# Softmax weights spread in four products of 192 columns, laid token by token in PSUM

## The chip, the cores and the metric
The kernel runs on all 8 cores of one Trainium2 chip. Every core computes half of one batch row's tokens and exchanges nothing with the others. The metric is the device time of the slowest core, in microseconds (us). The time before is 87.34 us, the median of 3 runs (87.22 to 87.37).

## The reference
`x` is 4 x 1024 x 512 and `cond` 4 x 512. There are 16 heads of 64 channels, so 1024 channels in all.

```
q = x @ WQ + bq;  k = x @ WK + bk;  ak = cond @ WK + bk;  av = cond @ WV + bv
k_shift[l] = (k[l-1], k[l], k[l+1])            # three taps, zero beyond the ends
K = (ak, k_shift);  V = (av, k_shift)          # the keys serve as values
alpha = softmax(q . K / 8)                      # over the 4 entries, per token and head
out = x + (sum over entries of alpha * V) @ WO + bo
```

## The kernel before
A core has 512 tokens in two halves (`h` = 0, 1) of `HALF` = 256. The 1024 channels lie on the partitions in 8 chunks `c` of 128; a chunk holds 8 channels of each of the 16 heads. Tokens run along the free dimension, in single precision or in its `F32R` form. Each product of large matrices is made of three passes (high x high, high x low part, low x high).

Each engine has an order of work written out by hand, tied together by semaphores:

- **TensorE** (PE): keys and queries of half 0, then of half 1 (L342), 12 products of about 256 columns for each chunk. `collect_scores` (L403) sums score terms over channels. `spread_weights(h)` (L414, L416) takes the weights of the softmax, which lie compactly as 4 groups of `GT` = 64 tokens on 4 strips of 32 partitions, back to all 128 partitions: a product with the table `spread[:, g, :]` for each group. It stands between the keys and the queries of chunk 2 of half 1 for h = 0, and behind `output_of(0, 0, 1)` for h = 1. Then the output product of half 0 and half 1 (`output_of`, L438, L439, L442; the last rows L425 to L427), three products of 512 columns for each chunk and tile of 128 tokens. The low part of a chunk needs `att_ready`, which VectorE gives.
- **VectorE** (DVE): `score_terms` (L632, three taps of 256 tokens, 768 elements), `sum_scores` (L641), the softmax (L676 to L691, which ends in `group_alpha`), `value_terms` (L651, 768 elements: (key + `key_to_value`) * `alpha`, 8 chunks for each half, 16 in all), `value_low` (L663) and the residual (L698, L703). `own_value` (L658) sums the three taps of two chunks with a reduction whose input is read tap by tap for each token.
- **GpSimd** (POOL): sums the taps of the other 14 chunks with two additions (`pair_taps` L808, `add_value` L815), and subtracts for the low parts of weights (`weight_low` L776), one behind each of the first sums.
- **ScalarE** (ACT): keys out of PSUM (L531), high parts of weights (L507) and of attention (`value_high`, L546), the exponential.

`alpha` before is one run in PSUM, tap outermost: `ps_s[:, 0:768]` as 3 taps of 256 tokens. Taps 0 and 1 fill the first bank (512 elements), tap 2 lies in the second. A group of 64 tokens is therefore spread by one product of 128 columns for taps 0 and 1, and by one of 64 columns for tap 2. `window(c, h)` reads the keys of a chunk as 3 overlapping runs of 256 (tap j starts at token j); `value_term` is a buffer of 3 x 256 in SBUF, tap outermost, with `V_SLOTS` = 4 of them.

DVE's order from the weights of half 1 on is: `value_low(0,6)`, `value_low(0,7)`, `value_terms(1,0)`, `value_terms(1,1)`, `own_value(1,0)`, `value_terms(1,2)`, then `value_low(1,c-3)` and `value_terms(1,c)` for c = 3 to 7, `value_low(1,5)`, `own_value(1,7)`, `value_low(1,6)`, `value_low(1,7)`.

Of the kernel before, what the change touches and what calls it, by code (L numbers as in the profile page):

```python
# [32 lines left out]
F32R = mybir.dt.float32r  # L33
ALU = mybir.AluOpType
# [3 lines left out]
P = 128  # L38
# [3 lines left out]
HALF = TOK // 2  # L42
# [8 lines left out]
GROUPS = P // STRIP  # L51
GT = HALF // GROUPS
BANK = 512
TAPS = 3
# [6 lines left out]
V_SLOTS = 4  # L61
# [42 lines left out]
def build(nc, xT, wts, cond_rows, bo_rows, biases_in, tables_in, out):  # L104
    with ExitStack() as ctx:
        def sb(name, shape, dt=F32):
            return ctx.enter_context(nc.sbuf_tensor(name, shape, dt))

        def ps(name, shape):
            return ctx.enter_context(nc.psum_tensor(name, shape, F32))  # L110

        def sem(name):
# [19 lines left out]
        value_term = [value_terms_apart[:, n] for n in range(V_SLOTS - 1)]  # L132
# [3 lines left out]
        expd = sb("expd", [P, TAPS + 1, GT])  # L136
        norm = sb("norm", [P, GT])
        whole_alpha = sb("whole_alpha", [P, TAPS, GT])
        group_alpha = sb("group_alpha", [P, TAPS, GT], F32R)

        pair_value = sb("pair_value", [P, PAIRS, HALF])
        value = sb("value", [P, VALS, HALF])
# [12 lines left out]
        low_rows = collect[:, STRIP:STRIP + 1]  # L155
# [3 lines left out]
        spread = sb("spread", [P, GROUPS, P], F32R)  # L159
# [5 lines left out]
        key_to_value = sb("key_to_value", [P, NC])  # L165
# [6 lines left out]
        ps_s = ps("ps_s", [P, 2 * C])  # L172
# [9 lines left out]
        high_alpha = [ps_o0[h][:, (TAPS + 2) * GT:(2 * TAPS + 2) * GT].rearrange("p (j n) -> p j n", j=TAPS)  # L182
                      for h in range(2)]
        cond_row = ps_o0[1]
        alpha = ps_s[:, 0:TAPS * HALF].rearrange("p (j n) -> p j n", j=TAPS)


        score_sum = [bank[:, 0:TAPS * HALF].rearrange("p (j n) -> p j n", j=TAPS) for bank in (ps_s, ps_o01)]
# [53 lines left out]
        def value_summed(h, c):  # L242
            if (h, c) in DVE_SUMS:
                return own_value_ready, DVE_SUMS.index((h, c)) + 1
            return pool_value_ready, POOL_SUMS.index((h, c)) + 1
# [28 lines left out]
        def window(c, h):  # L274

            first = keys[:, c, h * HALF:(h + 1) * HALF]
            return bass.AP(first.tensor, first.offset, [list(first.ap[0]), [1, TAPS], [1, HALF]])
# [4 lines left out]
        def each_tap(row, taps=TAPS):  # L282
            return row.unsqueeze(1).to_broadcast([P, taps, row.shape[-1]])

        def group(g):
            return slice(g * GT, (g + 1) * GT)
# [44 lines left out]
        def _(pe):  # L331
# [75 lines left out]
            def spread_weights(h):  # L407
                if h == 0:
                    pe.wait_ge(spread_ready, GROUPS)
                else:  # L410
                    pe.wait_ge(value_term_ready, NC)
                pe.wait_ge(group_alpha_ready, h + 1)
                for g in range(GROUPS):
                    pe.matmul(alpha[:, 0:2, group(g)], spread[:, g, :], group_alpha[:, 0:2, :], start=True, stop=True)  # L414
                for g in range(GROUPS):
                    mm = pe.matmul(alpha[:, 2, group(g)], spread[:, g, :], group_alpha[:, 2, :], start=True, stop=True)  # L416
                mm.then_inc(alpha_ready, 1)

            def last_rows_of(c, n):
# [43 lines left out]
            for c in range(NC):  # L463
                keys_of(1, c)
                if c == 0:
                    for cc in range(SUMMED - 1, NC):
                        collect_scores(0, cc)
                if c == 6:
                    for cc in range(SECOND_SUMMED - 1, 5):
                        collect_scores(1, cc)  # L470
                if c == 2:
                    spread_weights(0)
                queries_of(1, c)
# [6 lines left out]
            pe.wait_ge(score_term_ready, 2 * NC)  # L480
            output_of(0, 0, 1)
            spread_weights(1)
            for c in range(NC - 2, NC):
                output_of(0, c, 0)
# [106 lines left out]
        def _(dve):  # L591
            steps = [0]

            def step(ins):

                steps[0] += 1
                ins.then_inc(dve_step, 1)
                return steps[0]
# [45 lines left out]
            def value_terms(h, c):  # L644
                if c == 0:
                    dve.wait_ge(alpha_ready, h + 1)
                    dve.wait_ge(key_to_value_ready, 1)
                n = SEQ[h, c]
                if n >= V_SLOTS:
                    dve.wait_ge(*value_summed(*HALVES[n - V_SLOTS]))  # L650
                dve.scalar_tensor_tensor(value_term[n % V_SLOTS], window(c, h), key_to_value[:, c:c + 1], alpha,  # L651
                                         ALU.add, ALU.mult).then_inc(value_term_ready, 1)

            def own_value(h, c):
# [26 lines left out]
            def softmax_weights(h):  # L681
                dve.wait_ge(exp_ready, h + 1)
                n = step(dve.tensor_reduce(norm[:], expd.rearrange("p j n -> p n j"), AX.X, ALU.add))
                dve.wait_ge(dve_step, n)
                n = step(dve.reciprocal(inverse[h], norm[:]))
                dve.wait_ge(dve_step, n)
                dve.tensor_tensor(high_alpha[h].bitcast(F32R), expd[:, 0:TAPS, :], each_tap(inverse[h]), ALU.mult)
                n = step(dve.tensor_tensor(whole_alpha[:], expd[:, 0:TAPS, :], each_tap(inverse[h]), ALU.mult))
                dve.wait_ge(dve_step, n)

                dve.scalar_tensor_tensor(group_alpha[:], whole_alpha[:], low_rows, high_alpha[h], ALU.mult,  # L691
                                         ALU.subtract).then_inc(group_alpha_ready, 1)

            def add_residual(t, cols=slice(0, C)):
                dve.wait_ge(o_done, t + 1)
                dve.wait_ge(resid_ready, 16)
                rows = raw_slot(("x", t))[:, cols]
                return dve.tensor_tensor(rows, ps_o[t][:, cols], rows, ALU.add)  # L698
# [28 lines left out]
            logits_shifted(0)  # L727
            cond_value_of(3)
            softmax_weights(0)
            score_terms(1, 0)  # L730
            score_terms(1, 1)
            sum_scores(1, 1)
            value_terms(0, 0)
            score_terms(1, 2)
            sum_scores(1, 2)
            value_terms(0, 1)
            score_terms(1, 3)
            value_low(0, 0)
            value_terms(0, 2)
            value_low(0, 1)  # L740
            value_terms(0, 3)
# [6 lines left out]
            logits_shifted(1)  # L748
            value_low(0, 5)
            softmax_weights(1)  # L750
            value_low(0, 6)
            value_low(0, 7)
# [14 lines left out]
            n = step(add_residual(TILES - 1, LAST_COLS[1]))  # L767
# [136 lines left out]
```

## Time and profile before

| | |
|---|---|
| median of 3 runs | 87.34 us |
| span of the profiled execution (slowest core) | 85.1 us, from its first to its last instruction |
| spans of the 8 cores | 84.0 to 85.1 us |
| mean granted TensorE clock of the 8 cores | 0.995 to 1.000 of 2.4 GHz |
| busy: PE, DVE, POOL, ACT | 79.6, 65.9, 58.8, 38.3 us |

The profile gives the span alone as the profiled execution's own time; the difference to the median, 2.2 us, lies around the instructions (start and end of a launch). An engine's busy time is the sum of its instructions' durations, overlaps counted once. A matmul's duration includes its passage through the array, so the distance from one start to the next is what a stream of them costs.

### The profile page before, as it was taken

The numbers are of one execution on the slowest core, as the hardware profiler recorded it, in microseconds if no ns is written. First come the engines' busy times: TensorE is split into PE (matmuls) and PEld (weight loads), VectorE is DVE, ScalarE is ACT, GpSimd is POOL, SyncE is SP. The second block draws the span as 40 slices with busy tenths as digits, with TensorE's granted clock in tenths as the row PEclk, the third lists the DMA queues.
The fourth block names the chain that finished last, engine by engine and source line by source line (L and its number), as shares of the span: only waits on it lengthen the run. The fifth ranks groups of instructions, "written<-read, shape, count | busy, mean of one in ns | idle before, by whom it ended". The sixth has DMA issues, their size and how long they took to land.

```text
span 85.1 us, 1573 instructions; the slowest of 8 cores (84.0 to 85.1 us)
## 1 busy us (share of the span) xinstructions
PE 79.6 (94%) x578; PEld 71.5 (84%) x578; DVE 65.9 (78%) x97; ACT 38.3 (45%) x93; POOL 58.8 (69%) x64
## 2 busy tenths in 40 slices
PE   5986899999999999999999999999999999999940
PEld 4764799999999997999999996995878888888830
DVE  2063526586559886995999899999997999999980
ACT  6332489744968080799153463342320223322200
POOL 0000099999999999719999999998960689983000
PEclk9999999999999999999999999999999999999999
DMA  2869999999889885599993200000006991000084
GB/s 32 244 154 292 309 323 279 236 242 261 253 270 368 230 238 163 132 166 227 265 293 96 74 0 0 0 0 8 4 0 82 190 201 20 0 0 0 0 324 170
DMA packets 7447, 13.07 MB, mean 154 GB/s; under 512 B 912, under 2 KB 1296, under 8 KB 7440
## 3 DMA queue, kind: packets, MB, share of 16 engines
q1 hardware_dynamic: 6912, 11.93, 49.6%
q0 software_dynamic: 528, 1.05, 7.5%
q8 instruction: 4, 0.07, 0.4%
q14 instruction: 3, 0.02, 0.1%
HBM read 11.93 MB, written 1.05 MB: 153 GB/s over the span
## 4 chain that ended last, share of the span: by engine, by line
PE 65%; DVE 18%; DMA 8%; issue 3%; SPq 1%; ACT 1%; DVEq 0%
PE ps_k L342 27%; PE ps_q L342 27%; DMA x_raw<-in_xT 8%; DVE value_terms_apart L651 6%; DVE wk_lo L663 6%; PE ps_o L403 4%; DVE raw L698 2%; DVE value L658 2%; PE ps_o L438 2%; PE ps_o L442 2%; PE ps_o L439 2%; DVE x_raw L651 1%; PE ps_s L416 1%; SPq L299 1%; PE ps_s L414 1%
## 5 line engine op out<-in xcount | busy, mean ns | idle before, releaser
L776 POOL TENSOR_TENSOR wk_lo<-raw,wk_hi 128x512 fp32r<-128x512 f32 x7 | 9.1, 1297 | 10.0 <-ACT wk_hi L507 10.0
L651 DVE SCALAR_TENSOR_TENSOR value_terms_apart<-keys,key_to_value,ps_s 128x768 f32<-128x768 f32 x12 | 11.9, 1002 | 0.5 <-PE ps_s L416 0.5
L808 POOL TENSOR_TENSOR pair_value<-value_terms_apart 128x256 f32<-128x256 f32 x11 | 9.0, 821 | 3.5 <-DVE value_terms_apart L651 3.5
L342 PE MATMUL ps_q<-x_hi,wq_hi 128*128 128x256 f32 x64 | 10.8, 287 | 0.6 <-ACT wq_hi L507 0.6
L531 ACT ACTIVATE keys<-ps_k,neg_cond_key 128x257 f32<-128x257 f32 (+1 forms) x16 | 7.6, 476 | 7.9 <-PE ps_k L342 7.9
L632 DVE SCALAR_TENSOR_TENSOR score_terms_apart<-ps_q,biases,keys 128x768 f32<-128x768 f32 x8 | 8.1, 1013 | 3.7 <-PE ps_q L342 2.5
L342 PE MATMUL ps_k<-x_hi,wk_hi 128*128 128x258 f32 (+1 forms) x64 | 10.7, 286 | 0.3 <-ACT x_hi L514 0.3
L342 PE MATMUL ps_k<-x_hi,wk_lo 128*128 128x258 f32 (+1 forms) x64 | 10.6, 285 | 0.2 <-DVE wk_lo L603 0.2
L342 PE MATMUL ps_k<-x_lo,wk_hi 128*128 128x258 f32 (+1 forms) x64 | 10.7, 285 | 0.0
L342 PE MATMUL ps_q<-x_hi,wq_lo 128*128 128x256 f32 x64 | 10.5, 284 | 0.0
L342 PE MATMUL ps_q<-x_lo,wq_hi 128*128 128x256 f32 x64 | 10.4, 281 | 0.0
L776 POOL TENSOR_TENSOR wo_lo<-raw,wo_hi 128x512 fp32r<-128x512 f32 x8 | 10.3, 1292 | 0.1
L342 PEld LDWEIGHTS ps_q<-x_hi,wq_hi 128*128 128x128 f32 x64 | 8.7, 189 | 1.7 <-ACT wq_hi L507 1.1
L546 ACT ACTIVATE wk_hi<-value,cond_value_biased 128x256 fp32r<-128x256 f32 x8 | 4.1, 512 | 12.9 <-POOL value L815 6.8
L342 PEld LDWEIGHTS ps_k<-x_hi,wk_hi 128*128 128x128 f32 x64 | 8.9, 189 | 0.6 <-ACT x_hi L514 0.5
L815 POOL TENSOR_TENSOR value<-pair_value,value_terms_apart 128x256 f32<-128x256 f32 x11 | 8.4, 763 | 1.4
L342 PEld LDWEIGHTS ps_k<-x_hi,wk_lo 128*128 128x128 f32 x64 | 8.8, 190 | 0.5 <-DVE wk_lo L603 0.4
L342 PEld LDWEIGHTS ps_k<-x_lo,wk_hi 128*128 128x128 f32 x64 | 9.0, 190 | 0.1
L776 POOL TENSOR_TENSOR wq_lo<-raw,wq_hi 128x512 fp32r<-128x512 f32 x7 | 9.1, 1302 | 0.0
L342 PEld LDWEIGHTS ps_q<-x_hi,wq_lo 128*128 128x128 f32 x64 | 8.8, 189 | 0.2 <-DVE wq_lo L603 0.2
L342 PEld LDWEIGHTS ps_q<-x_lo,wq_hi 128*128 128x128 f32 x64 | 8.9, 189 | 0.0
L507 ACT ACTIVATE wq_hi<-raw 128x512 fp32r<-128x512 f32 x8 | 5.1, 632 | 2.7 <-DMA raw<-in_wq 2.7
(104 smaller groups left out, 167.9 us busy)
## 6 DMA issues: line engine op xcount, KB each, us to landing
raw<-in_wk SPq DMA_DIRECT2D x8, 256.0 KB, 5.6
raw<-in_wq SPq DMA_DIRECT2D x8, 256.0 KB, 6.4
raw<-in_wv SPq DMA_DIRECT2D x8, 256.0 KB, 5.3
raw<-in_wo SPq DMA_DIRECT2D x8, 256.0 KB, 4.3
x_raw<-in_xT SPq DMA_DIRECT2D x4, 264.0 KB, 6.8
raw<-in_x SPq DMA_DIRECT2D x4, 256.0 KB, 3.9
raw<-in_bo POOLq DMA_DIRECT2D x1, 1024.0 KB, 9.3
out<-raw SPq DMA_DIRECT2D x3, 256.0 KB, 2.4
```

The lines of the kernel that those rows point to most:

```text
L342: mm = pe.matmul(dst, stat[a](k), mov[b](k), start=(a, b, k) == (0, 0, 0), stop=(a, b, k) == last)
L403: mm = pe.matmul(logits[h][g * STRIP:(g + 1) * STRIP, 0:taps], collect[:, 0:STRIP], src[:, 0:taps, group(g)], start=first, stop=c == NC - 1)
L438: pe.matmul(dst, hi, w_hi["o"][:, c, :], start=c == 0, stop=False)
L507: act.activation(w_hi[w][:, c, :], raw_slot(item), ACT.Copy).then_inc(w_hi_ready, 1)
L531: act.activation(dst, src, ACT.Identity, bias=neg_cond_key[:, c:c + 1]).then_inc(k_ready, 1)
L546: act.activation(att_hi[h][:, c, :], value[:, SEQ[h, c] % VALS, :], ACT.Identity, bias=cond_value_biased[:, c:c + 1]).then_inc(att_hi_read ...
L632: dve.scalar_tensor_tensor(dst, each_tap(ps_q[n % 2][:, 0:HALF]), bq[:, c:c + 1], window(c, h), ALU.add, ALU.mult).then_inc(score_term_rea ...
L651: dve.scalar_tensor_tensor(value_term[n % V_SLOTS], window(c, h), key_to_value[:, c:c + 1], alpha, ALU.add, ALU.mult).then_inc(value_term_ ...
L663: dve.scalar_tensor_tensor(att_lo[h][:, c, :], value[:, SEQ[h, c] % VALS, :], cond_value_biased[:, c:c + 1], att_hi[h][:, c, :].bitcast(F3 ...
L776: pool.tensor_tensor(w_lo[w][:, c, :], raw_slot(item), w_hi[w][:, c, :].bitcast(F32), ALU.subtract).then_inc(w_low_pool, 1)
L808: pool.tensor_tensor(pair_value[:, n % PAIRS, :], own[:, 0, :], own[:, 1, :], ALU.add).then_inc(pair_ready, 1)
L815: pool.tensor_tensor(value[:, seq % VALS, :], pair_value[:, n % PAIRS, :], value_term[seq % V_SLOTS][:, 2, :], ALU.add).then_inc(pool_valu ...
```

## The change
Three things move together. `alpha` is laid token by token: in each of the two banks of `ps_s` lie 128 tokens of 3 taps, 384 elements in one run. `group_alpha` gets the same order, [64 tokens, 3 taps], so each group is spread by one product of 192 columns. `value_terms` has to walk all its operands in alpha's order, so its innermost dimension is the tap: it reads alpha in one run for each bank, the keys as token n, n+1, n+2, n+1, ..., and it writes `value_term` (whose layout stays as it was, tap outermost, for POOL's sums) with a step of 256 elements, 1024 bytes, from each element to the next. The last step of the softmax writes `group_alpha` with a step of 3 elements.

```diff
-        group_alpha = sb("group_alpha", [P, TAPS, GT], F32R)
+        group_alpha = sb("group_alpha", [P, GT, TAPS], F32R)
...
-        alpha = ps_s[:, 0:TAPS * HALF].rearrange("p (j n) -> p j n", j=TAPS)
+        alpha = ps_s[:].rearrange("p (b n) -> p b n", b=2)[:, :, 0:TAPS * P].rearrange("p b (n j) -> p b n j", j=TAPS)
...
                 for g in range(GROUPS):
-                    pe.matmul(alpha[:, 0:2, group(g)], spread[:, g, :], group_alpha[:, 0:2, :], start=True, stop=True)
-                for g in range(GROUPS):
-                    mm = pe.matmul(alpha[:, 2, group(g)], spread[:, g, :], group_alpha[:, 2, :], start=True, stop=True)
+                    mm = pe.matmul(alpha[:, g // 2, group(g % 2)], spread[:, g, :], group_alpha[:], start=True, stop=True)
                 mm.then_inc(alpha_ready, 1)
...
-                dve.scalar_tensor_tensor(value_term[n % V_SLOTS], window(c, h), key_to_value[:, c:c + 1], alpha,
+                dst, src = (part.rearrange("p j (b n) -> p b n j", b=2) for part in (value_term[n % V_SLOTS], window(c, h)))
+                dve.scalar_tensor_tensor(dst, src, key_to_value[:, c:c + 1], alpha,
                                          ALU.add, ALU.mult).then_inc(value_term_ready, 1)
...
-                dve.scalar_tensor_tensor(group_alpha[:], whole_alpha[:], low_rows, high_alpha[h], ALU.mult,
+                dve.scalar_tensor_tensor(group_alpha.rearrange("p n j -> p j n"), whole_alpha[:], low_rows, high_alpha[h], ALU.mult,
                                          ALU.subtract).then_inc(group_alpha_ready, 1)
```

## Rows read from the trace of the kernel before

**Rows 1.** Busy time of the engines in two stretches of core 5
```profile
39.40:64.00 24.60, 24.60 (x216) 22.15 (x214) 23.97 (x32) 10.01 (x21) 22.56 (x25) 1.00 0.25 72
64.00:82.50 18.50, 17.78 (x87) 14.81 (x85) 17.81 (x25) 4.10 (x8) 9.61 (x12) 1.00 0.42 85
```

**Rows 2.** Waits, 39.4 to 64 us (first two), then 64 to 82.5 us
```profile
DVE att_lo L663 <- ACT att_hi L546: 0.4, 2, 0.3
PEld ps_o L403 <- DVE x_raw L632: 0.2, 1, 0.2
...
DVE value_terms_apart L651 <- PE ps_s L416: 0.5, 1, 0.5
```

**Rows 3.** Timeline of PE; start us, us, what
```profile
58.89 0.51 PE L403 MATMUL ps_o<-x_raw,tables 128*32 128x192 f32 x8
...
79.96 0.39 PE L442 MATMUL ps_k<-wo_hi,wk_lo 128*128 128x512 f32 x1
```

**Rows 4.** Timeline of DVE, same columns
```profile
57.81 1.00 DVE L632 SCALAR_TENSOR_TENSOR x_raw<-ps_q,biases,keys 128x768 f32<-128x768 f32 x1
...
62.92 0.42 DVE L691 SCALAR_TENSOR_TENSOR group_alpha<-whole_alpha,tables,ps_o 128x192 fp32r<-128x192 f32 x1
63.25 0.88 DVE L663 SCALAR_TENSOR_TENSOR att_lo<-value,cond_value_biased,att_hi 128x256 fp32r<-128x256 f32 x2
64.59 1.94 DVE L651 SCALAR_TENSOR_TENSOR value_terms_apart<-keys,key_to_value,ps_s 128x768 f32<-128x768 f32 x2 [0.47 <-PE ps_s L416]
...
79.17 0.48 DVE L663 SCALAR_TENSOR_TENSOR wk_lo<-value,cond_value_biased,wk_hi 128x256 fp32r<-128x256 f32 x1 [0.19 <-ACT wk_hi L546]
```

**Rows 5.** Chain that ended last: start us, us, what
```profile
43.30 1.43 PE ps_q L342 x12
...
63.74 0.39 PE ps_s L414 x4
64.14 0.43 PE ps_s L416 x4
```

**Rows 6.** Groups of DVE instructions: xcount | busy us, mean ns | idle before
```profile
L651 DVE SCALAR_TENSOR_TENSOR value_terms_apart<-keys,key_to_value,ps_s 128x768 f32<-128x768 f32 x12 | 11.9, 1002 | 0.5 <-PE ps_s L416 0.5
...
L683 DVE TENSOR_REDUCE norm<-expd 128x64 f32<-128x256 f32 x2 | 1.3, 626 | 0.0
...
L658 DVE TENSOR_REDUCE value<-value_terms_apart 128x256 f32<-128x768 f32 x1 | 1.0, 1033 | 0.0
...
L676 DVE TENSOR_REDUCE peak<-ps_o 128x64 f32<-128x256 f32 x2 | 0.8, 416 | 0.7 <-PE ps_o L403 0.7
...
L698 DVE TENSOR_TENSOR raw<-ps_k,raw 128x256 f32<-128x256 f32 x2 | 0.7, 411 | 0.0
...
L698 DVE TENSOR_TENSOR raw<-ps_o,raw 128x512 f32<-128x512 f32 x1 | 0.7, 682 | 0.0
```

**Rows 7.** Timeline of DVE, the low parts L663 of both stretches
```profile
47.63 0.96 DVE L663 SCALAR_TENSOR_TENSOR att_lo<-value,cond_value_biased,att_hi 128x256 fp32r<-128x256 f32 x1 [0.25 <-ACT att_hi L546]
...
51.28 0.94 DVE L663 SCALAR_TENSOR_TENSOR att_lo<-value,cond_value_biased,att_hi 128x256 fp32r<-128x256 f32 x1
...
54.00 1.05 DVE L663 SCALAR_TENSOR_TENSOR att_lo<-value,cond_value_biased,att_hi 128x256 fp32r<-128x256 f32 x1
...
57.07 0.82 DVE L663 SCALAR_TENSOR_TENSOR att_lo<-value,cond_value_biased,att_hi 128x256 fp32r<-128x256 f32 x1 [0.17 <-ACT att_hi L546]
...
68.33 0.47 DVE L663 SCALAR_TENSOR_TENSOR wk_lo<-value,cond_value_biased,wk_hi 128x256 fp32r<-128x256 f32 x1
...
71.42 0.92 DVE L663 SCALAR_TENSOR_TENSOR wk_lo<-value,cond_value_biased,wk_hi 128x256 fp32r<-128x256 f32 x1
72.26 1.00 DVE L651 SCALAR_TENSOR_TENSOR value_terms_apart<-keys,key_to_value,ps_s 128x768 f32<-128x768 f32 x1
```

**Rows 8.** Timeline of POOL beside the last two of them
```profile
71.31 0.74 POOL L815 TENSOR_TENSOR value<-pair_value,x_raw 128x256 f32<-128x256 f32 x1
72.01 0.93 POOL L808 TENSOR_TENSOR pair_value<-value_terms_apart 128x256 f32<-128x256 f32 x1
```

## The prediction, on record before the changed kernel ran
> **What bounds the kernel now.** I read the busy time by stretch first. From 39.4 to 64.0 us, where half 1's projections and half 0's values run, PE is busy all the time, DVE for 23.97 of 24.60 us and POOL for 22.56; from 64.0 to 82.5, PE for all of its timeline but a remainder at the end, DVE for 17.81 of 18.50 and POOL for 9.61. The granted clock is 1.00 (2.4 GHz) in both [rows 1]. So two engines are nearly full, and neither can be called the bound from a share. The waits settle how they stand to each other. DVE waits 0.4 us in two places for attention's high part and, once, 0.5 us for the spread weights; PE's only wait for DVE is 0.2 us for the last score terms of half 1, at the collection [rows 2]. The reader is to see that these two meet with hardly any slack: `score_terms(1,7)` ends at 57.81 + 1.00 = 58.81, and PE's collection of it starts at 58.89 [rows 3, 4]. At the end it is the same: `value_low(1,7)` ends at 79.65 [rows 4], and PE needs it for the product that starts at 79.96 [rows 3]. DVE has about 0.3 us of slack there and none at 58.9.
>
> The chain of waits names the spread of half 1: four products in 0.39 us and four in 0.43 [rows 5], then DVE. On DVE's side, `group_alpha` is done at 62.92 + 0.42 = 63.34, two low parts fill it to 64.13, and it then sits 0.47 us until the weights are spread [rows 4].
>
> **The change part by part.**
>
> *Products.* The eight cost 0.39 + 0.43 = 0.82 us, and one of 128 columns takes the same 0.10 us as one of 64 [rows 5]: the price is for each product, not each column. A product of 256 columns takes 1.43/12 = 0.12 us [rows 5]. One of 192 lies between, so four cost 0.40 to 0.48; I take 0.42, and 0.40 us less for each half. In half 0 it moves PE ahead by 0.40 at 40 us, but PE then reaches the collection at 58.9 earlier and waits there for DVE, which is no earlier: DVE starts `value_terms(0,0)` behind its own score work. Worth 0. In half 1 it removes at most DVE's idle 0.47 us, and PE reaches its end 0.40 us sooner. If DVE's instructions kept their price the kernel would gain 0.40; if DVE becomes later by itself, its lows and other work come last and the whole 0.47 of idle goes.
>
> *`value_terms`.* This is the disputed price. There are 16, at 1.002 us each [rows 6], and each now writes 768 elements with a hop of 1024 bytes from every one to the next, and reads the keys in short overlapping runs. No instruction of the trace writes so. Three reductions read so. `norm` reads four values 256 bytes apart from SBUF for each output, `peak` does the same from PSUM: 626 against 416 ns for 256 elements, 0.82 ns more for each element [rows 6]. The reduction of `own_value` reads 768 elements with a hop of 1024 bytes in 1033 ns [rows 6]. A run costs (682 - 411)/256 = 1.06 ns an element [rows 6], so 1033 - 768 * 1.06 leaves 219 ns of fixed cost, and by that fixed cost `norm` takes (626 - 219)/256 = 1.59 ns an element, 0.53 too much. So the rows price a hopping access at nothing (`own_value`), 0.53 or 0.82 ns. Times 768: D = 0, 0.41 or 0.63 us for each `value_terms`. I take D = 0.50, between the last two: `own_value` hops only on its reads and writes one value for three read, `value_terms` writes every element. All three stay in the range. Reading alpha from PSUM in one run for each bank is what it was, 0.
>
> In `norm`'s direction points a rule of the Trainium skill, "Vector Engine (DVE) Microarchitecture Reference", section 5.2, Measured stream behaviour on trn2: an SBUF port of VectorE keeps its rate only on pairs of adjacent words, and a destination that hops at every element took 1.71 ns a column in place of 1.05. By it D would be an estimated 768 * 0.66 = 0.50 us and the sum the one below. `norm` against `peak` agrees with it (0.82 ns an element), `own_value` does not (1033 ns for 768 hopping reads).
>
> *`group_alpha`.* 192 elements with a step of 12 bytes: by the same excesses 0.10 to 0.16 us a half, 0 at the least. I take 0.13; in half 0 DVE has time afterwards, so it counts once.
>
> *What hides D.* The low parts (L663) take 0.47 us alone and 0.82 to 1.05 in company [rows 7]. The one at 71.42 runs while POOL's addition of 71.31 goes on to 72.05, and the next addition, begun at 72.01, takes 0.93 in place of 0.74 [rows 8]: both read two operands from SBUF and hold each other up. A slower DVE meets fewer of POOL's additions. (The Trainium skill says it as a rule, "SBUF — State Buffer", Who interferes with whom: a VectorE instruction with two SBUF inputs and a GpSimd read exclude each other. By it the cover would be the same sum.) In the middle stretch the four long ones shown hold 0.49 + 0.47 + 0.58 + 0.35 = 1.9 us of this, and DVE's two waits 0.4 more [rows 2, 7]; in the last stretch five like that of 71.42 hold 5 * 0.45 = 2.25 us. But POOL is 92% busy in the middle [rows 1], so it will go on colliding there; it is 52% busy in the last.
>
> Middle: 8 * 0.50 = 4.0 us more of DVE's work, all ahead of the collection or of `group_alpha(1)`, on a path without slack. Between 0 and 2.3 is covered; I take 1.5, so +2.5. Last stretch: 8 * 0.50 = 4.0, of which the collisions cover 0 to 2.25 and the slack at the end 0.3; I take 2.0, so +2.0. PE then waits for DVE, at the queries and collections of half 1 and at the low parts of the output product.
>
> Sum: 2.5 + 2.0 + 0.13 - 0.47 = +4.2 us, on the profiled span of 85.1, gives 89.3. The median of the runs stands 2.2 us above that span, in which nothing of the kernel's work lies, so the same sum on 87.3 gives **91.5 us**. With D = 0.41 and the same cover 16 * 0.41 - 3.5 + 0.1 - 0.47 = +2.7, 90.0 us. With D = 0.63 it is 10.1 - 3.5 + 0.2 - 0.5 = +6.3, 93.6 us; with D = 0.63 and cover of only 1.5, 95.6 us. With D = 0.41 and the full cover (2.3 + 2.55), +1.3, 88.6 us.
>
> **The rivals.**
>
> *Hopping writes are free (faster).* For it speaks `own_value`: reading with exactly this hop runs at full rate [rows 6], and the write port may do the same. Then D = 0, alpha is ready 0.40 us sooner, DVE's idle 0.47 shrinks to 0.07, and PE, which never waits in the last stretch, ends 0.40 sooner: 86.9 us. Against it: `norm`. It decides as long as D is below about 0.03 us; above that the 16 of them eat the 0.4, as there is no slack at 58.9. Should four products cost 0.48 the gain is 0.34 and the time 87.0.
>
> *Small D, swallowed.* With D of 0.03 to 0.1 the excess is 0.5 to 1.6 us, of which the cover takes two thirds or more, and 0.4 comes back from the spread: within 0.2% of 87.3.
>
> *The price is well above what reads show.* A write that hops could need a read of its line first. At twice `norm`'s excess, 1.64 ns, D = 1.26, the 16 cost 20.2 us, the cover of 4.8 is used up, +15: about 102 us. Nothing in the trace speaks for it or against it but that no store of this kind is there.
>
> *The products don't get cheaper.* If four of 192 columns cost 0.82 there is no gain to set against DVE; the rows speak against it (128 and 64 columns cost the same [rows 5]). It would add at most 0.4 to each case and changes no sign of the likeliest.
>
> **How the numbers follow.** Chances: D of 0.2 to 0.8 us, the forecast, 0.61; free writes 0.27; swallowed 0.07; far dearer 0.05. The forecast's own range is 88.6 to 95.6 us. Leaving out no more than 2 in 10 forces the range to take in the faster case: 86.7 (86.9 less a little more of the half-0 gain) to 95.6. About 0.2% is what a measurement of this kernel can tell from no change: faster by more 0.27, within 0.07, slower 0.61 + 0.05 = 0.66.
>
> **What would show it.** Right: `value_terms` L651 at about 1.5 us in place of 1.0, all 16; `group_alpha` at 0.52 to 0.58 in place of 0.42; four products of 192 columns in 0.42 us; no idle of DVE behind the spread of half 1; the low parts of the last stretch near 0.5 us; PE waiting for DVE, first at `score_terms` of half 1 and then at low parts of the output product. If L651 stands at 1.0 the first rival holds, and everything is decided by that one row. Wrong in size: a D other than that of the reductions, or POOL's additions taking the collisions on themselves. PE could also lose its granted clock when it has to wait; its waits would be of some tenths of a us, and the clock has been 1.00 throughout.

## The result and the profile after

The changed kernel takes 92.68 us, the median of 4 runs (92.37 to 93.29), against 87.31 (87.22 to 87.37): the ratio is 1.0627, with a 95% interval of 1.0594 to 1.0661. It is 5.4 us slower. The forecast was 91.5, in a range of 86.7 to 95.6.

The spans of the cores come first; four of the eight stand for both kinds. Some cores kept their clock, some did not, and those that did are about a microsecond shorter.

```profile
core 0: 89.3 us, clock 1.000
core 1: 89.0 us, clock 1.000
...
core 6: 90.6 us, clock 0.976
core 7: 88.6 us, clock 1.000
```

DVE's groups (busy us, mean ns, idle before) answer to [rows 6] and [rows 7]: `value_terms`, the low parts of the last stretch, and `group_alpha`.

```profile
L652 DVE SCALAR_TENSOR_TENSOR value_terms_apart<-keys,key_to_value,ps_s 128x768 f32<-128x768 f32 x12 | 19.1, 1607 | 1.1 <-PE ps_s L416 1.1
...
L664 DVE SCALAR_TENSOR_TENSOR wk_lo<-value,cond_value_biased,wk_hi 128x256 fp32r<-128x256 f32 x8 | 3.8, 471 | 0.2 <-ACT wk_hi L546 0.2
...
L692 DVE SCALAR_TENSOR_TENSOR group_alpha<-whole_alpha,tables,ps_o 128x192 fp32r<-128x192 f32 x2 | 1.0, 480 | 0.1
```

`value_terms` went from 1.00 to 1.61 us, and the low parts of the last stretch from a mean of 0.75 to 0.47, what they take alone: they no longer collide with POOL. Their row before was:

```profile
L663 DVE SCALAR_TENSOR_TENSOR wk_lo<-value,cond_value_biased,wk_hi 128x256 fp32r<-128x256 f32 x8 | 6.0, 750 | 0.2 <-ACT wk_hi L546 0.2
```

Now PE's timeline of core 6 (start us, us, what, idle before), answering to [rows 3] and [rows 5]:

```profile
61.59 0.53 PE L405 MATMUL ps_o<-x_raw,tables 128*32 128x192 f32 x8 [2.43 <-DVE x_raw L632]
...
62.44 0.63 PE L439 MATMUL ps_o<-wo_lo,att_hi 128*128 128x512 f32 x1
62.87 0.63 PE L442 MATMUL ps_o<-wo_hi,att_lo 128*128 128x512 f32 x1
...
66.04 0.39 PE L439 MATMUL ps_o<-wo_lo,att_hi 128*128 128x512 f32 x1
66.27 0.39 PE L442 MATMUL ps_o<-wo_hi,att_lo 128*128 128x512 f32 x1
...
67.87 0.58 PE L416 MATMUL ps_s<-group_alpha,spread 128*128 128x192 f32 x4
```

PE waits 2.43 us for the last score terms. Output products behind that wait then start 0.43 us apart (62.44, 62.87), and 0.23 us apart later (66.04, 66.27). The busy time by stretch (its length, then PE, PEld, DVE, ACT, POOL, then the granted clock) tells what happened; core 6:

```profile
60.00:62.00 2.00, 0.41 (x8) 0.16 (x8) 2.00 (x4) 0.51 (x1) 1.86 (x3) 1.00 0.00 0
62.00:64.00 2.00, 2.00 (x9) 1.56 (x6) 1.97 (x4) 0.20 (x1) 0.80 (x2) 0.58 0.05 12
64.00:66.00 2.00, 2.00 (x6) 1.56 (x6) 1.85 (x5) 1.13 (x3) 1.97 (x2) 0.56 0.00 0
66.00:68.00 2.00, 2.00 (x11) 1.63 (x10) 1.34 (x4) 0.00 (x0) 0.12 (x1) 1.00 0.04 3
```

The granted clock was 0.58 from 62 to 64 us and 0.56 from 64 to 66: most of these 4 us ran at the lower of the two levels, 1.2 GHz. Core 0 had the same wait and kept its clock:

```profile
61.13 0.53 PE L405 MATMUL ps_o<-x_raw,tables 128*32 128x192 f32 x8 [2.43 <-DVE x_raw L632]
```

```profile
62.00:64.00 2.00, 2.00 (x10) 1.63 (x9) 1.89 (x5) 0.63 (x2) 1.14 (x2) 1.00 0.03 8
```

On DVE of core 6 (columns as before), answering to [rows 4]:

```profile
60.53 1.00 DVE L632 SCALAR_TENSOR_TENSOR x_raw<-ps_q,biases,keys 128x768 f32<-128x768 f32 x1
...
66.15 0.48 DVE L692 SCALAR_TENSOR_TENSOR group_alpha<-whole_alpha,tables,ps_o 128x192 fp32r<-128x192 f32 x1
66.50 0.87 DVE L664 SCALAR_TENSOR_TENSOR att_lo<-value,cond_value_biased,att_hi 128x256 fp32r<-128x256 f32 x2
68.49 3.02 DVE L652 SCALAR_TENSOR_TENSOR value_terms_apart<-keys,key_to_value,ps_s 128x768 f32<-128x768 f32 x2 [1.12 <-PE ps_s L416]
...
75.93 1.61 DVE L652 SCALAR_TENSOR_TENSOR value_terms_apart<-keys,key_to_value,ps_s 128x768 f32<-128x768 f32 x1
77.38 0.46 DVE L664 SCALAR_TENSOR_TENSOR wk_lo<-value,cond_value_biased,wk_hi 128x256 fp32r<-128x256 f32 x1
77.75 1.61 DVE L652 SCALAR_TENSOR_TENSOR value_terms_apart<-keys,key_to_value,ps_s 128x768 f32<-128x768 f32 x1
...
84.88 0.48 DVE L664 SCALAR_TENSOR_TENSOR wk_lo<-value,cond_value_biased,wk_hi 128x256 fp32r<-128x256 f32 x1 [0.19 <-ACT wk_hi L546]
```

The idle ahead of `value_terms(1,0)` did not go on this core, it grew from 0.47 to 1.12 us. From start to next start `value_terms` costs 77.38 - 75.93 = 1.45 us, where it was 73.18 - 72.26 = 0.92: 0.53 more, less than the durations say, as an instruction overlaps the next.

Starts read on DVE's timeline cut the kernel into stretches that agree within 0.1 us among the cores of one kind, which makes them sharper than the medians. The table gives them in us; "clock kept" is core 0, "clock lost" core 6 of the changed kernel; before is core 5.

| stretch | before | clock kept | clock lost |
|---|---|---|---|
| first `value_terms(0,0)` to `peak` of half 1 | 18.37 | 21.09 | 21.09 |
| `peak` of half 1 to `value_terms(1,0)` | 4.93 | 4.59 | 5.57 |
| `value_terms(1,0)` to the end of the last DVE instruction | 17.99 | 19.80 | 19.79 |

### The profile page after: what moved, and what is told of

Its sections match the earlier page's. It is cut to its first block, busy times and chain, and to the rows that moved or that the text cites. A ratio compares the mean times of both kernels' runs of the same rounds, so it can differ in the third digit from the quotient of the medians.

```text
span 90.6 us, 1557 instructions; the slowest of 8 cores (88.6 to 90.6 us)
## 1 busy us (share of the span) xinstructions
PE 81.8 (90%) x570; PEld 71.2 (79%) x570; DVE 70.9 (78%) x97; ACT 38.3 (42%) x93; POOL 58.8 (65%) x64
## 3 DMA queue, kind: packets, MB, share of 16 engines
q0 software_dynamic: 528, 1.05, 6.8%
HBM read 11.93 MB, written 1.05 MB: 143 GB/s over the span
## 4 chain that ended last, share of the span: by engine, by line
DVE 38%; PE 32%; issue 9%; DMA 8%; ACT 6%; SPq 2%; POOL 1%; DVEq 0%
DVE value_terms_apart L652 17%; PE ps_k L344 12%; PE ps_q L344 11%; DMA raw<-in_wk 8%; DVE x_raw L652 4%; DVE score_terms_apart L632 3%; DVE att_lo L664 3%; ACT raw L535 3%; DVE wk_lo L664 2%; DVE raw L699 2%; PE ps_o L438 2%; DVE value L659 2%; DVE x_raw L632 2%; PE ps_o L439 2%; PE ps_o L442 2%
## 5 line engine op out<-in xcount | busy, mean ns | idle before, releaser
L652 DVE SCALAR_TENSOR_TENSOR value_terms_apart<-keys,key_to_value,ps_s 128x768 f32<-128x768 f32 x12 | 19.1, 1607 | 1.1 <-PE ps_s L416 1.1
L546 ACT ACTIVATE att_hi<-value,cond_value_biased 128x256 fp32r<-128x256 f32 x8 | 4.1, 507 | 9.3 <-POOL value L816 9.3
```

Of the source, the lines that this page charges most:

```text
L546: act.activation(att_hi[h][:, c, :], value[:, SEQ[h, c] % VALS, :], ACT.Identity, bias=cond_value_biased[:, c:c + 1]).then_inc(att_hi_read ...
L652: dve.scalar_tensor_tensor(dst, src, key_to_value[:, c:c + 1], alpha, ALU.add, ALU.mult).then_inc(value_term_ready, 1)
```

## The experiments

### Which access of value_terms is dear

The changed kernel with four forms of `value_terms`, by chunk: (hop, short), (hop, flat), (run, short), (run, flat), each as destination and source.

```diff
+                hop, short = (part.rearrange("p j (b n) -> p b n j", b=2) for part in (value_term[n % V_SLOTS], window(c, h)))
+                run = value_term[n % V_SLOTS].rearrange("p j n -> p (j n)").rearrange("p (b n j) -> p b n j", b=2, j=TAPS)
+                flat = x_hi[:, 0].bitcast(F32).rearrange("p k n -> p (k n)")[:, 0:TAPS * HALF].rearrange("p (b n j) -> p b n j", b=2, j=TAPS)
+                scale = key_to_value[:, c:c + 1]
+                if c % 4 == 0:
+                    dve.scalar_tensor_tensor(hop, short, scale, alpha, ALU.add, ALU.mult).then_inc(value_term_ready, 1)
...
```

> The changed kernel with four forms of value_terms, by chunk: c % 4 = 0 as changed (write hops 1024 bytes at every element, keys read in short runs); 1: the write hops, the source is one run of 768 of another SBUF tile; 2: the write is one run, the keys are read in short runs; 3: both are runs. Alpha is read as in the changed kernel. What the sums of values then hold is not the reference's; only the durations are read. If the write alone is the price: about 1.61, 1.61, 1.00, 1.00 us. If the short overlapping runs of the read are the price: 1.61, 1.00, 1.61, 1.00. If each bears a part: form 1 and form 2 lie between 1.0 and 1.6.

DVE's groups on core 4, L656, L658, L660 and L662 for the four forms in that order:

```profile
L658 DVE SCALAR_TENSOR_TENSOR value_terms_apart<-x_hi,key_to_value,ps_s 128x768 f32<-128x768 f32 x4 | 6.5, 1628 | 0.0
L656 DVE SCALAR_TENSOR_TENSOR value_terms_apart<-keys,key_to_value,ps_s 128x768 f32<-128x768 f32 x4 | 6.4, 1612 | 0.1
...
L660 DVE SCALAR_TENSOR_TENSOR value_terms_apart<-keys,key_to_value,ps_s 128x768 f32<-128x768 f32 x4 | 4.0, 1004 | 0.0
L662 DVE SCALAR_TENSOR_TENSOR x_raw<-x_hi,key_to_value,ps_s 128x768 f32<-128x768 f32 x4 | 4.0, 1002 | 0.0
```

The write alone is the price: 1.61 and 1.63 us where it hops, 1.00 where it runs. The short overlapping runs of the keys cost nothing. With half of the 16 writes in runs the kernel, whose sums of values are then not those of the reference, took 89.01 us in its one run.

### Which steps are dear, for the write and for the read

```diff
+STEPS = (1, 2, 3, 4, 24, 64, 256, 384)
...
+                if step < 256:
+                    hop = (dst, src)[h].rearrange("p (m i) -> p i m", i=step)
+                else:
+                    hop = (dst, src)[h].rearrange("p (j m) -> p m j", m=step)
...
+                dst, src = (dst, hop) if h else (hop, src)
```

> The changed kernel with value_terms of 768 elements that read two runs and write with a step, in half 0, and read with a step and write a run, in half 1; steps by chunk 1, 2, 3, 4, 24, 64 words, then a hop of 256 words among three rows and of 384 among two. Values are not the reference's; only durations are read. By the excess of norm over peak (0.82 ns an element) every step of 4 words or more costs 1.6 us on either side, and step 1 costs 1.0. By the whole reduction of own_value a read with a hop of 256 words costs nothing (1.0 us) while the write does (1.6 us). By group_alpha after the change (0.48 in place of 0.42 us for 192 elements, 0.33 ns each) a write with a step of 3 words costs about 1.26 us.

With a step of 4 words, say, the elements are taken 4 words apart to the end of the 768, and then again from one word further on. So from a step of 2 on, no two that follow each other lie side by side. The sums are not those of the reference here either.

DVE's timeline on core 0; half 0, where the write steps, up to 61.70, then half 1, where the read does. L666, L668, L670, L672 have steps of 2, 3, 4 and 24 words, L676 the hop of 256.

```profile
44.95 1.00 DVE L666 SCALAR_TENSOR_TENSOR value_terms_apart<-x_hi,key_to_value,ps_s 128x768 f32<-128x768 f32 x1
...
47.20 1.26 DVE L668 SCALAR_TENSOR_TENSOR value_terms_apart<-x_hi,key_to_value,ps_s 128x768 f32<-128x768 f32 x1
...
49.33 1.61 DVE L670 SCALAR_TENSOR_TENSOR x_raw<-x_hi,key_to_value,ps_s 128x768 f32<-128x768 f32 x1
...
51.69 2.11 DVE L672 SCALAR_TENSOR_TENSOR value_terms_apart<-x_hi,key_to_value,ps_s 128x768 f32<-128x768 f32 x1
...
59.00 1.55 DVE L676 SCALAR_TENSOR_TENSOR value_terms_apart<-x_hi,key_to_value,ps_s 128x768 f32<-128x768 f32 x1
...
74.99 2.12 DVE L672 SCALAR_TENSOR_TENSOR value_terms_apart<-x_hi,key_to_value,ps_s 128x768 f32<-128x768 f32 x1
...
79.32 1.12 DVE L676 SCALAR_TENSOR_TENSOR value_terms_apart<-x_hi,key_to_value,ps_s 128x768 f32<-128x768 f32 x1
```

| step in words | 1 | 2 | 3 | 4 | 24 | 64 | 256, three rows | 384, two rows |
|---|---|---|---|---|---|---|---|---|
| write, us | 1.00 | 1.00 | 1.26 | 1.61 | 2.11 | 1.63 | 1.55 | 1.58 |
| read, us | 1.01 | 1.01 | 1.24 | 1.58 | 2.12 | 1.62 | 1.12 | 1.03 |

Up to 64 words read and write cost the same; 24 words is the dearest. On hops between two or three rows they part: the read costs little (1.12 us) or almost nothing (1.03), the write nearly as much as a step of 4. That is the difference between `own_value` (1033 ns, a read) and `value_terms` (1607 ns, a write). The step of 3 cost what `group_alpha`'s excess had said. That 24 words would be dearer than 4 was not expected.

### Filling TensorE's wait

```diff
+FILL = 9
...
                     for cc in range(5, NC):
+                        if cc == NC - 1:
+                            for _ in range(FILL):
+                                pe.matmul(ps_o[1][:], att_hi[0][:, 0, 0:P], w_hi["o"][:, 0, :], start=True, stop=True)
                         collect_scores(1, cc)
```

> The changed kernel with nine products of 512 columns, whose result nobody reads, put into TensorE's wait of 2.43 us ahead of the last collection of half 1. Theory: that wait lowers the granted clock, the seven or eight output products behind it run at 1.2 GHz, the spread of half 1 comes about 1.1 us late and DVE idles 1.12 us. With the wait filled the clock stays at 1.00, DVE's idle ahead of value_terms(1,0) goes to 0 and the time falls by about 1.0 us, to 91.5 to 91.8. Rival: the idle is TensorE's order of work, not its clock: the time stays at 92.7 and the idle at 1.1.

PE's timeline on core 5:

```profile
58.69 2.34 PE L482 MATMUL ps_q<-wo_hi,att_hi 128*128 128x512 f32 x9
61.22 0.53 PE L406 MATMUL ps_o<-x_raw,tables 128*32 128x192 f32 x8 [0.19 <-DVE x_raw L636]
...
62.26 0.40 PE L443 MATMUL ps_o<-wo_hi,att_lo 128*128 128x512 f32 x1
62.49 0.40 PE L439 MATMUL ps_o<-wo_hi,att_hi 128*128 128x512 f32 x1
...
66.42 0.66 PE L417 MATMUL ps_s<-group_alpha,spread 128*128 128x192 f32 x4 [0.32 <-DVE group_alpha L696]
```

And the stretch behind the wait, columns as above, with the granted clock at 1.00:

```profile
62.00:64.00 2.00, 2.00 (x10) 1.62 (x9) 1.90 (x5) 0.55 (x2) 1.05 (x2) 1.00 0.00 0
```

91.34 us, 1.0461 of before (1.0414 to 1.0508), against 1.0627 unfilled. With the wait filled the output products keep their 0.23 us, the spread of half 1 waits for `group_alpha` and no longer the other way round, DVE has no idle ahead of `value_terms(1,0)` on any of the 8 cores, and all have the stretches of "clock kept" above. More work made the kernel 1.4 us faster by the two ratios (1.3 by the medians). The theory of the clock is shown, and TensorE's order of work falls as the cause.

The kernels of the first two experiments waited at the same collection as well, each in its one run. With the four forms the wait was 1.30 to 1.36 us, and no core lost its clock (means of 0.992 to 1.000). With the steps it was 2.16 to 2.18 us, five of eight cores show a lower clock, and on those DVE sat idle for 1.14 to 1.20 us. What decides which cores lose the clock is not shown.

### One half at a time

Half 1 as before (token order in half 0 alone); the second kernel has the same edit with the halves exchanged. The products and `group_alpha` follow in the same way (not shown here):

```diff
-                dst, src = (part.rearrange("p j (b n) -> p b n j", b=2) for part in (value_term[n % V_SLOTS], window(c, h)))
+                dst, src, weights_of = value_term[n % V_SLOTS], window(c, h), alpha_taps
+                if h == 0:
+                    dst, src = (part.rearrange("p j (b n) -> p b n j", b=2) for part in (dst, src))
+                    weights_of = alpha
```

> The changed kernel with half 1 as before: token order, hopping writes and four products in half 0 alone. Theory (DVE's writes, less what POOL's collisions cover, plus the clock): the last score terms come 2.2 us late and group_alpha(1) 2.7 us late, as in the changed kernel; TensorE waits about 2.4 us at the last collection, its clock falls, and with eight products in half 1 DVE idles about 1.5 us ahead of value_terms(1,0); the last stretch is as before. +2.7 + 1.0 = +3.7 us, 91.0. Rival: the cover is shared between the halves and most of the loss lies in the last stretch: below 89.5.

> The changed kernel with half 0 as before: token order, hopping writes and four products in half 1 alone. Theory: nothing moves up to 62.9 us, the clock stays at 1.00, DVE's idle of 0.47 goes, eight value_terms cost 0.53 more from start to start and the low parts of the last stretch fall from 0.92 to 0.47 us: +4.2 - 2.4 - 0.4 = +1.4 us, 88.7. Both halves alone then sum to about +5.1 of the +5.4. Rival: no cover in the last stretch, +3.8 us, 91.1.

Half 0 alone: 91.04 us, 1.0426 (1.0376 to 1.0476). PE waits 2.42 to 2.45 us at the last collection, six of eight cores show a lower clock, and on those DVE idles longest, with its work of the last stretch as before (core 6):

```profile
69.04 1.94 DVE L663 SCALAR_TENSOR_TENSOR value_terms_apart<-keys,key_to_value,ps_s 128x768 f32<-128x768 f32 x2 [1.53 <-PE ps_s L424]
```

Half 1 alone: 89.09 us, 1.0194 (1.0150 to 1.0238); PE has no wait at the last collection, no core of the profile lost its clock (0.994 to 1.000), and the idle of 0.47 is gone. PE waits later: at low parts of the output product, 0.45 to 0.50 us once and about 0.16 once more, as in the changed kernel; before it had no such wait. By the stretches half 1 costs 1.45 us, as expected, by the medians 1.7. Together 4.26% + 1.94% = 6.2% against 6.27%: the halves add up. Half 0 costs 2.7 us of DVE's work and about 1 us of clock, half 1 costs 17.97 to 19.77 us in the last stretch, 1.8, less 0.35 of idle.

### Four products without the hop: four words a token

The kernel before, with a fourth word of zero for each token:

```diff
-        group_alpha = sb("group_alpha", [P, TAPS, GT], F32R)
+        group_alpha = sb("group_alpha", [P, GT, 4], F32R)
-        alpha = ps_s[:, 0:TAPS * HALF].rearrange("p (j n) -> p j n", j=TAPS)
+        alpha_by_token = ps_s[:]
+        alpha = alpha_by_token.rearrange("p (n j) -> p j n", j=4)[:, 0:TAPS]
...
+                    mm = pe.matmul(alpha_by_token[:, g * 4 * GT:(g + 1) * 4 * GT], spread[:, g, :], group_alpha[:],
+                                   start=True, stop=True)
```

> The kernel before with four products for each half and no hop in SBUF but in group_alpha: alpha has four words a token (three taps and a zero) in one run of 1024 over the two banks, each product has 256 columns, and value_terms keeps its order, tap by tap, reading alpha from PSUM with a step of 4 words. Theory: peak shows that hops in PSUM are free, so value_terms stays at 1.00 us; four products cost 0.48 in place of 0.82 and group_alpha 0.06 more, DVE's idle of 0.47 shrinks to about 0.2; the time falls by 0.2 to 0.3 us, to 87.0 to 87.1. Rival: a step in PSUM costs as one in SBUF does, value_terms takes 1.3 to 1.6 us and the time rises to 90 or more. Second rival: DVE alone bounds the end less than it seems and nothing moves.

86.95 us, 0.9967 (0.9937 to 0.9997), barely clear of no change. Two groups of DVE on core 1:

```profile
L651 DVE SCALAR_TENSOR_TENSOR value_terms_apart<-keys,key_to_value,ps_s 128x768 f32<-128x768 f32 x12 | 12.0, 1004 | 0.2 <-PE ps_s L415 0.2
...
L691 DVE SCALAR_TENSOR_TENSOR group_alpha<-whole_alpha,tables,ps_o 128x192 fp32r<-128x192 f32 x2 | 1.1, 564 | 0.1
```

Reading alpha from PSUM with a step of 4 words is free (1.004 us), while the same step written to SBUF by `group_alpha` costs 0.15 us for 192 elements. The idle of 0.47 shrinks to 0.20 as expected.

One thing was not expected. DVE's prices are those of the kernel before here, and still the first stretch of the table in the result, 18.37 to 18.40 us before, takes 17.93 to 17.98 us on four of the eight cores and 18.36 to 18.38 on the other four. On the short ones the five low parts in it cost 3.4 to 3.6 us from start to start and TensorE has no wait at the last collection; on the long ones they cost 4.1 and TensorE waits 0.22 to 0.23 us. So the four products of half 0 are worth 0.4 us on half of the cores; what decides on which is not shown, and the slowest core sets the time.

The step can be moved to TensorE's read of its moving operand:

```diff
-        group_alpha = sb("group_alpha", [P, GT, 4], F32R)
+        group_alpha = sb("group_alpha", [P, 4, GT], F32R)
...
-                    mm = pe.matmul(alpha_by_token[:, g * 4 * GT:(g + 1) * 4 * GT], spread[:, g, :], group_alpha[:],
+                    mm = pe.matmul(alpha_by_token[:, g * 4 * GT:(g + 1) * 4 * GT], spread[:, g, :], group_alpha.rearrange("p j n -> p n j"),
```

> The run of four words with group_alpha left tap by tap: no hop in SBUF is written at all, TensorE reads the moving operand as tokens with a step of 64 words between taps, in four products of 256 columns for each half. Theory: TensorE reads at its rate (0.12 us a product), group_alpha is back at 0.42 us, and the time is that of the four-word kernel or up to 0.1 us less, 86.8 to 87.0. Rival: TensorE reads a step slowly, a product costs 0.3 us or more, and the spread takes over 1 us: 87.3 to 88.5.

87.12 us, 0.9970 (0.9942 to 0.9999): the same gain as with the write in `group_alpha`, and not the bit more that was allowed for, though `group_alpha` is back at 0.42 us. Two of eight cores have the short first stretch (18.03 and 18.04 us). The four products take 0.73 us with the last one's passage in it, as with the operand in a run (0.71): TensorE reads a step of 64 words freely. The row is of core 3:

```profile
64.12 0.73 PE L415 MATMUL ps_s<-group_alpha,spread 128*128 128x256 f32 x4
```

### Token order to the end: POOL reads the step

```diff
+        def token_terms(n):
+            return value_term[n % V_SLOTS].rearrange("p j n -> p (j n)").rearrange("p (n j) -> p n j", j=TAPS)
...
-                dst, src = (part.rearrange("p j (b n) -> p b n j", b=2) for part in (value_term[n % V_SLOTS], window(c, h)))
+                dst = token_terms(n).rearrange("p (b n) j -> p b n j", b=2)
+                src = window(c, h).rearrange("p j (b n) -> p b n j", b=2)
...
-                own = value_term[SEQ[h, c] % V_SLOTS]
+                own = token_terms(SEQ[h, c]).rearrange("p n j -> p j n")
-                pool.tensor_tensor(value[:, seq % VALS, :], pair_value[:, n % PAIRS, :], value_term[seq % V_SLOTS][:, 2, :],
+                pool.tensor_tensor(value[:, seq % VALS, :], pair_value[:, n % PAIRS, :], token_terms(seq)[:, :, 2],
```

> The changed kernel with value_term token by token as well: value_terms writes one run, and POOL's additions and own_value's reduction read it with a step of 3 words. value_terms returns to 1.00 us. Theory: the price of the hop moves to POOL, whose additions read the step (0.74 to about 1.0 us or more for 256 elements), and POOL is 92% busy in the middle stretch: 4 to 8 us are lost there, 91 to 95 us. Rival: POOL reads a step of 12 bytes at full rate, and the time falls to 87.0, the gain of the four products.

> The kernel of e7 again, in more rounds and beside the two below: value_terms writes one run, POOL's additions read a step of 3 words, four products of 192 columns for each half. If e7 was no accident of four runs: 86.0 to 86.5, 1.0 to 1.6% faster than before. If it was: 86.9 to 87.3.

My theory fell: 86.25 us, 0.9864 (0.9817 to 0.9911), and on repetition 86.19 us, 0.9849 (0.9802 to 0.9895). POOL's groups on core 2 in the repetition, and then on core 5 before:

```profile
L820 POOL TENSOR_TENSOR value<-pair_value,value_terms_apart 128x256 f32<-128x256 f32 x11 | 8.9, 808 | 1.4
L813 POOL TENSOR_TENSOR pair_value<-value_terms_apart 128x256 f32<-128x256 f32 x11 | 8.4, 760 | 2.4 <-DVE value_terms_apart L656 2.2
```

```profile
L808 POOL TENSOR_TENSOR pair_value<-value_terms_apart 128x256 f32<-128x256 f32 x11 | 9.0, 821 | 3.5 <-DVE value_terms_apart L651 3.5
L815 POOL TENSOR_TENSOR value<-pair_value,value_terms_apart 128x256 f32<-128x256 f32 x11 | 8.4, 763 | 1.4
```

The two additions take 760 + 808 ns, where they took 821 + 763 before (the collisions sit in these figures). For the two together POOL reads a step of 3 words at no cost, but not for each. The first, which reads the step on both inputs, is 0.10 us shorter: 0.64 for 0.74 us where it ran short before, 0.82 for 0.92 where it ran long. The second, which reads it on one input, is 0.07 us longer, mostly 0.81 for 0.74. Why the first is shorter is not shown. This kernel keeps the four products and beats both, the kernel before and the changed one.

### What the four products are worth there

The same kernel with eight products of 96 columns for each half (`pieces = 2`), and with eight in half 0 alone (`pieces = 2 - h`):

```diff
-                    mm = pe.matmul(alpha[:, g // 2, group(g % 2)], spread[:, g, :], group_alpha[:], start=True, stop=True)
+                    for n in range(pieces):
+                        own = slice(n * GT // pieces, (n + 1) * GT // pieces)
+                        mm = pe.matmul(alpha[:, g // 2, group(g % 2)][:, own], spread[:, g, :], group_alpha[:, own],
+                                       start=True, stop=True)
```

> The kernel of e9 with eight products of 96 columns for each half in place of four of 192, nothing else. Theory: a product costs 0.10 us whatever its columns up to 192, so the spread takes 0.8 us again, DVE idles 0.4 us ahead of value_terms(1,0), and the time is 0.3 to 0.45 us above e9. The rest of e9's gain on the kernel before (0.6 to 0.9 us) then belongs to the order in which value_terms writes and POOL reads. Rival: the products bear all of the gain, and this kernel stands at 87.3.

> The kernel of e9 with eight products of 96 columns in half 0 and four of 192 in half 1. Theory of the prediction: the four products of half 0 are worth nothing, because TensorE gives the 0.40 us back at the collection of the last score terms; the time is that of e9 within 0.1 us. Rival: half 0 is worth as much as half 1, and the time lies midway between e9 and e10 or at e10.

Eight: 87.12 us, 0.9958 (0.9929 to 0.9988). Eight in half 0 only: 86.71 us, 0.9918 (0.9889 to 0.9947). Eight products are 0.93 us slower than four, where 0.3 to 0.45 was expected, and eight in half 0 alone 0.52, where at most 0.1 was. The intervals overlap in part, but the stretches settle it, as they agree within 0.06 us over the 8 cores of each profile:

| stretch, mean of 8 cores, us | before | eight | eight in half 0 | four |
|---|---|---|---|---|
| `value_terms(0,0)` to `peak` of half 1 | 18.38 | 18.39 | 18.38 | 17.91 |
| `peak` of half 1 to `value_terms(1,0)` | 4.93 | 4.99 | 4.59 | 4.58 |
| `value_terms(1,0)` to the end | 17.96 | 17.71 | 17.68 | 17.68 |

Half 1's four products are worth 0.41 us, half 0's 0.47: the rival held for half 0. The reason stands on DVE's timeline, core 4, four products first:

```profile
55.13 1.02 DVE L635 SCALAR_TENSOR_TENSOR first_score_term<-ps_q,biases,keys 128x768 f32<-128x768 f32 x1 [0.24 <-PE ps_q L347]
```

and then eight in half 0:

```profile
55.21 1.02 DVE L639 SCALAR_TENSOR_TENSOR first_score_term<-ps_q,biases,keys 128x768 f32<-128x768 f32 x1 [0.71 <-PE ps_q L347]
```

DVE, whose low parts collide less here (a mean of 618 ns in half 0 where it was 724), gets ahead and waits 0.71 us for half 1's queries; with four products 0.24. That they collide less fits POOL's first addition, which is 0.10 us shorter in both kernels; no run shows it apart. Where DVE waits for TensorE in the middle, TensorE's 0.4 us counts. The last 0.25 us, in the last stretch, come with the token order: `own_value` reads one run (0.94 us in place of 1.03) and the long low parts take 0.87 to 0.89 in place of 0.91 to 0.92.

## Why the prediction held, and where a step of it did not

**Products.** 0.42 us for four was right: from the first product to the next work of PE it was 68.29 - 67.87 = 0.42 in the changed kernel. "Worth 0" in half 0 fits the changed kernel, whose PE waits 2.43 us at the last collection anyway. It is not so in general: with the token order to the end it is 0.47 us, and with four words a token, where DVE's prices are as before, 0.4 on four of eight cores.

**`value_terms`.** The taken D of 0.50 us met 0.53 from start to start; the instruction's duration rose by 0.61, which is the upper bound, 0.63, from `norm` against `peak`. The first rival is refuted by the row on which the prediction said everything hung, and the second experiment shows why `own_value` misled: the free hop is a privilege of reads between a few rows. That the excess of `norm`, a read with a step of 64 words, carries over to a write with a hop of 256 was in part luck: at 64 words a read and a write cost the same (1.62, 1.63), at 256 they don't (1.12, 1.55), and no row before could tell. The rule of the Trainium skill ("Vector Engine (DVE) Microarchitecture Reference", section 5.2, Measured stream behaviour on trn2), a destination that hops at every element at 1.71 ns a column in place of 1.05, gives an estimated 0.50 us, and the trace agrees: 0.53 from start to start. The rule on pairs in the same section of the Trainium skill, full rate only for runs of two or more words side by side, holds for the steps from 3 words on (1.24 us and more), but not for a step of 2, which cost nothing here (1.00 us) though no two elements are side by side. The 1.73 ns a column that the Trainium skill gives there for one hopping source, with both sources in SBUF, is not what the hop among three rows showed for one SBUF source beside PSUM: 1.12 us, about 0.15 ns an element too much.

**`group_alpha`.** 0.13 us was too dear: 0.48 in place of 0.42, so 0.06. A step of 3 words costs 0.34 ns an element (0.26 us for 768 in the second experiment) and not 0.53 to 0.82.

**The cover.** Middle: 8 * 0.53 = 4.2 us of work, +2.72 measured (21.09 - 18.37), so 1.5 covered, as taken. Of it the five low parts in that stretch give 0.9 (2.96 us from start to start in place of 3.85), half of the 1.9 that was counted there, and DVE's two waits for attention's high part 0.4; the rest is mainly that `value_terms` cost 0.51 and not 0.53 each there. Last stretch: 4.2 us, +1.81, so 2.4 covered where 2.0 was taken; the low parts there fell to 0.47 each, as forecast. The slack of 0.3 us ahead of PE's product was hardly used: the gap went from 0.31 us (79.96 - 79.65) to 0.25. Middle and last together are +4.5, as in the sum (2.5 + 2.0), because two errors of 0.2 cancel: the middle cost 0.2 more, the last stretch 0.2 less.

**The step that missed is DVE's idle, "if DVE becomes later by itself ... the whole 0.47 of idle goes", and with it the sentence on the clock, that PE's waits would be of some tenths of a us.** On cores 0, 1 and 7 the idle did go, and from `peak` of half 0 to the end core 0 took 53.09 us in place of 48.91, +4.18 against the forecast sum of +4.2. On the other five PE's wait was followed by a lower clock, the idle grew to 1.07 to 1.15, and they set the time. The size of that wait was in my own numbers: DVE 2.2 us late at a collection without slack, and PE 0.4 us early, make a wait of over 2 us and not of tenths (2.5 us for eight `value_terms` is 2.2 for the seven ahead of that collection). The waits at low parts of the output product were of tenths, 0.44 to 0.49 and 0.16. The runs put the clock at about 1.0 us on a core that loses it (54.06 - 53.09) and at 1.4 us of the kernel's median (filled against unfilled).

The 5.4 us are then 4.2 as forecast and 1.0 to 1.4 of clock; the filled kernel, without the loss of clock, stands 4.1 us above before. Why the median loses 0.3 to 0.4 us more than a single core is not shown. The forecast of 91.5 left the clock out, and the measured 92.68 lies in its range because the range was wide for another reason, the price of the hop.

## What to carry to other kernels

Before changing an operand's order to save products, find which engine writes the last hop and price that write by its step: it was 0.5 us on each of 16 instructions to save 0.4 us twice. If a step is unavoidable, put it where it is free: here PSUM reads, TensorE's moving operand and POOL's two additions taken together took it at no cost, DVE's SBUF writes did not. And when a forecast makes an engine later that TensorE waits for, put a number on that wait: here 2.43 us of it lowered the clock on five of eight cores, and the work behind paid another 1.0 us.

## What was not expected of the hardware

- A VectorE access of SBUF with a step of 24 words (2.11 us for 768 elements) is dearer than one of 4 or 64 words (1.61, 1.62), for reads and writes alike.
- A read that hops among three rows of 1024 bytes costs 1.12 us, a write of the same pattern 1.55.
- VectorE reads and writes SBUF with a step of 2 words at the price of a run (1.00 and 1.01 us for 768 elements); a step of 3 costs 1.24 and 1.26.
- POOL's two additions read a step of 12 bytes at no cost together (760 and 808 ns for 256 elements, against 821 and 763 in runs): with the step on both inputs one was 0.10 us shorter, with the step on one input 0.07 longer.
- After a wait of 2.42 to 2.45 us the granted clock of TensorE fell on 5 of 8 cores in one profile and on 6 of 8 in another, and after one of 2.16 to 2.18 us on 5 of 8 in a third; those that kept it had the same wait. After one of 1.30 to 1.36 us it fell on none of 8.
- Nine useless products of 512 columns in that wait made the kernel 1.4 us faster.
